# Group sums by VectorE over token-layout squares in place of TensorE matmuls, and a last store in two pieces

### What does this kernel compute?

```python
def group_norm_retention(X):                 # block A: 8 heads of width 16
    Y = (Q @ K.T * decay) @ V                # per head
    Yn = (Y - mean(Y)) / sqrt(var(Y) + eps)  # over the 16 columns of a head
    return silu(X @ W_G) * (Yn * weight + bias) @ W_O

def top_half_ffn(h):                         # both blocks end with it
    s = h @ w_router                         # 256 of 512 tokens are taken
    up = sigmoid(top(s)) * (gelu(h @ W1 + b1) @ W2 + b2)
    return h.at[top_tokens].add(up)

x = x + 0.5 * ffn(norm(x))                   # block A
x = x + group_norm_retention(norm(x))
x = x + 0.5 * ffn(norm(x))
x = x + 0.5 * top_half_ffn(norm(x))
x = x + retention_4_heads(norm(x))           # block B
x = x + 0.5 * top_half_ffn(norm(x))
```

### What does the change do?

The fillers and the orders of the turns (`WARM_STEPS`, `TURNS_TAKEN`) are replaced, 18 filler matmuls in place of 27 in the steps. `sums` is gone. `yturn` writes two banks and signals each half; ScalarE squares the turned halves (`ysq`), and VectorE reduces over the 16 columns of a head. The bias row is centred in `centre1`, ahead of the output weight of block A, and no longer at the start of `centre2`. In block B of both lanes the second half of the down-projection (`rest`) is split, three quarters of it before `down3`. The store of the last two tiles of the second lane is two stores.

```diff
-WARM_STEPS = {("turn", A, 0): 2, ("gturn", A, 0): 3, ("x2turn", A, 0): 2, ("hturn", A, 0): 3,
-              ("up0", A, 0): 1, ("turn", A, 1): 3, ("qk", A, 1): 1, ("carry", A, 1): 1,
-              ("hturn", A, 1): 1, ("turn", B, 0): 2, ("gturn", B, 0): 2, ("up0", B, 0): 5,
-              ("up0", B, 1): 1}
+WARM_STEPS = {("turn", A, 0): 2, ("gturn", A, 0): 3, ("wo", A, 0): 1, ("ffn2", A, 0): 2,
+              ("ffn2", A, 1): 1, ("turn", B, 0): 1, ("gturn", B, 0): 3, ("up0", B, 0): 5}
...
     "tensor": (
-               "ffn1 turn qk v g qturn kturn states scores0 scores1 carry attend0 attend1 sums yturn "
+               "ffn1 turn qk v g qturn kturn states scores0 scores1 carry attend0 attend1 yturn "
...
-               "up0 up1 row down0 up2 up3 down1 down2 down3 count rest"),
+               "up0 up1 row down0 up2 up3 down1 down2 rest0 down3 count rest1"),
...
+            for b, count, j in ((0, 1, slice(0, 2)), (0, 2, slice(2, 4)), (1, 1, slice(0, 2)), (1, 2, slice(2, 3)), (1, 3, slice(3, 4))):
+                wait(sp, "out", b, count)
+                sp.dma_start(out[b].rearrange("p (j n) -> p j n", j=NT)[:, j], yout[b][:, j]).then_inc(s["store", b], 16)
...
                 elif step == "yturn":
                     wait(pe, "yt", b, 1)
-                    turned(b, 2, yt[b][:].rearrange("p (j n) -> p j n", j=NT), "ytok")
-                elif step == "sums":
-
-                    wait(pe, "sq", b, 1)
-                    wait(pe, "yt", b, 1)
-                    pe.wait_ge(s["mask_in"], 16)
-                    for j in range(NT):
-                        mm = nc.tensor.matmul(bank(b, 0, j * H0, H0), sq[b][:, j * P:(j + 1) * P], heads_s, start=True,
-                                              stop=True, skip_group_check=True)
-                    mm.then_inc(s["sums", b], 1)
+                    for j in range(NT):
+                        mm = nc.tensor.transpose(bank(b, 2 + j // 2, j % 2 * P, P), yt[b][:, j * P:(j + 1) * P], ident)
+                        if j % 2:
+                            mm.then_inc(s["ytok", b], 1)
...
-                    nc.scalar.activation(chunks(sq[b][:, 0:S]), y, ACT.Square).then_inc(s["sq", b], 1)
                     nc.scalar.copy(chunks(yt[b][:]), y).then_inc(s["yt", b], 1)
+                elif step == "ysq":
+                    for half in range(2):
+                        wait(act, "ytok", b, half + 1)
+                        nc.scalar.activation(sq[b][:, 2 * half * P:2 * (half + 1) * P], bank(b, 2 + half, 0, 2 * P), ACT.Square) \
+                            .then_inc(s["sq", b], 1)
...
+                    act.wait_ge(s["mid_in"], 32)
+                    centre(browc[:], brow[:], "cent_mod", parts=1)
...
                 elif step == "heads" and blk == A:
 
-                    wait(dve, "sums", b, 1)
+                    for half in range(2):
+                        at = slice(half * NT * H0 // 2, (half + 1) * NT * H0 // 2)
+                        wait(dve, "sq", b, half + 1)
+                        ins = nc.vector.tensor_reduce(gve[b][:, at], sq[b][:, 2 * half * P:2 * (half + 1) * P]
+                                                      .rearrange("p (h e) -> p h e", e=E0), AX.X, ALU.add)
+                    ordered(ins)
...
-                            if j % 2:
+                            if j % 2 or b == 1 and j == 2:
                                 ins.then_inc(s["out", b], 1)
```

More of the change, by code:

```diff
@@ L68 @@
 TURNS_TAKEN = {
[L69 to L73, removed]
+    "tensor": ("00100101010101001000011100100111000000000101001010010111101111010110101000111110"
+               "1101110000000101000100111111111111"),
+    "vector": "0011000110010000010100011111001010110100110011001001110001111011110011",
+    "scalar": "0001100100011010011010001010010001010011010110110111011110010000100101111111",
+    "gpsimd": "001011000011110000111001011001001111",
 }
@@ L241, in _ @@
                 load(rot[1][:].rearrange("p a n -> p (a n)"), rot1_d, "rot1_in")
+            for b, count, j in ((0, 1, slice(0, 2)), (0, 2, slice(2, 4)), (1, 1, slice(0, 2)), (1, 2, slice(2, 3)), (1, 3, slice(3, 4))):
+                wait(sp, "out", b, count)
+                sp.dma_start(out[b].rearrange("p (j n) -> p j n", j=NT)[:, j], yout[b][:, j]).then_inc(s["store", b], 16)
             for b in range(LANES):
[L244 to L250, removed]
+                wait(sp, "store", b, 32 + 16 * b)
         @block.tensor
@@ L771, in _ @@
                     act.wait_ge(s["mid_in"], 32)
-                    centre(browc[:], brow[:], "cent_mod", parts=1)
                     for f in range(NF):
@@ L1090, in _ @@
                 elif step == "heads" and blk == A:
-                    wait(dve, "sums", b, 1)
+                    for half in range(2):
[4 more added lines that the diff above has]
+                    ordered(ins)
                     ln = ve_ret[b][:].rearrange("p (j a) -> p j a", a=1).to_broadcast((P, NT, H0))
                     nc.vector.scalar_tensor_tensor(gve[b][:].rearrange("p (j h) -> p j h", h=H0),
-                                                   bank(b, 0, 0, NT * H0).rearrange("p (j h) -> p j h", h=H0),
+                                                   gve[b][:].rearrange("p (j h) -> p j h", h=H0),
                                                    P ** 3 / (E0 * EPS), ln, ALU.mult, ALU.add).then_inc(s["gve", b], 1)
@@ L1111, in _ @@
                         at = slice(half * NT * H1 // 2, (half + 1) * NT * H1 // 2)
-                        wait(dve, "sq", b, 1 + half + 1)
+                        wait(dve, "sq", b, 2 + half + 1)
                         ordered(nc.vector.tensor_reduce(gve[b][:, at], sq[b][:, half * S:(half + 1) * S]
@@ L1118, in _ @@
                 elif step == "t2" and blk == A:
-                    wait(dve, "ytok", b, 1)
+                    wait(dve, "ytok", b, 2)
                     wait(dve, "gated", b, 1)
-                    nc.vector.tensor_tensor(t2[b][:, 0:S], bank(b, 2), gw[b][:].rearrange("p j n -> p (j n)"), ALU.mult) \
+                    wait(dve, "sq", b, 2)
+                    nc.vector.tensor_tensor(t2[b][:, 0:S].rearrange("p (a n) -> p a n", a=2), banks(b, 2, 2)
+                                            .rearrange("p (a n) -> p a n", a=2)[:, :, 0:2 * P],
+                                            gw[b][:].rearrange("p (a j) n -> p a (j n)", a=2), ALU.mult) \
                         .then_inc(s["t2", b], 1)
```

### What did one profiled run look like?

One profiled execution on the slowest core, in us unless ns is written; L12 is line 12 of the kernel. 1 busy time (PEld: TensorE's weight loads), 2 busy tenths in 40 slices (PEclk: granted clock), 3 DMA queues, 4 the chain that ended last, 5 costly groups with the idle time before them and its releaser, 6 DMA issues.

```text
span 119.9 us, 4221 instructions; the slowest of 8 cores (118.5 to 119.9 us)
## 1 busy us (share of the span) xinstructions
PE 111.4 (93%) x1715; PEld 88.0 (73%) x1715; DVE 83.4 (70%) x261; ACT 72.6 (61%) x245; POOL 49.4 (41%) x93
## 2 busy tenths in 40 slices
PE   5899999979789999999999999999969999999990
PEld 1358888867657785599987699898558866996690
DVE  6667998992496348977599509698568785775632
ACT  4046859927996673994939690609733392929500
POOL 5033372497088974002595002574624573060000
PEclk9999999999967999999999999999999999999998
DMA  3899998000000000000000000000000000002002
GB/s 81 178 240 382 263 305 314 27 5 5 5 0 8 0 5 0 0 5 0 0 0 0 11 0 0 5 5 0 0 0 5 5 0 0 5 0 87 0 3 87
DMA packets 2501, 6.12 MB, mean 51 GB/s; under 512 B 289, under 2 KB 1202, under 8 KB 2354
## 3 DMA queue, kind: packets, MB, share of 16 engines
q1 hardware_dynamic: 2450, 5.84, 16.5%
q10 hardware_dynamic: 32, 0.02, 0.1%
HBM read 5.33 MB, written 0.52 MB: 49 GB/s over the span
## 4 chain that ended last, share of the span: by engine, by line
PE 75%; DVE 8%; ACT 7%; issue 5%; DMA 3%; DVEq 0%; ACTq 0%
PE ps L393 12%; PE ps L380 9%; PE ps L274 7%; PE ps L403 6%; PE ps L265 5%; PE ps L373 3%; PE ps L559 3%; PE ps L531 3%; PE ps L284 3%; PE ps L326 3%; PE ps L349 3%; DMA lead<-in_lead 3%; PE ps L257 2%; PE ps L443 2%; DVE work L1013 2%
## 5 line engine op out<-in xcount | busy, mean ns | idle before, releaser
L403 PE MATMUL ps<-ones_b 128*128 128x512 bf16 x38 | 14.0, 474 | 1.3 <-POOL ones_b L858 1.3
L663 ACT ACTIVATE sq<-x 128x129 f32<-128x129 f32 x32 | 9.6, 308 | 4.9 <-DVE x L994 4.8
L844 POOL TENSOR_TENSOR rstd<-ve,mhalf 128x2 f32<-128x2 f32 x12 | 8.3, 704 | 9.0 <-ACT sq L663 8.9
L810 ACT ACTIVATE work<-ps,mid 128x512 f32<-128x512 f32 x16 | 10.6, 693 | 2.2 <-PE ps L380 1.4
L380 PE MATMUL ps<-xt,mid 128*128 128x512 f32 x24 | 11.8, 593 | 0.0
L853 POOL TENSOR_TENSOR um<-um 128x96 f32<-128x96 f32 (+1 forms) x4 | 2.0, 488 | 20.2 <-DVE um L1084 12.4
L626 ACT COPY xt<-ps 128x256 f32<-128x256 f32 x12 | 4.0, 379 | 9.1 <-PE ps L265 9.1
L1186 DVE SCALAR_TENSOR_TENSOR above<-ps,own,mid 128x512 bf16<-128x512 f32 (+3 forms) x16 | 7.8, 545 | 1.5 <-PE ps L573 1.5
L1013 DVE TENSOR_TENSOR work<-ps,masks 128x1024 f32<-128x1024 f32 (+1 forms) x8 | 7.3, 948 | 2.1 <-PE ps L326 2.1
L393 PE MATMUL ps<-w_c,work 128*128 128x129 f32 x64 | 8.6, 277 | 0.0
L393 PE MATMUL ps<-mid,work 128*128 128x128 f32 x64 | 8.6, 278 | 0.0
(11 more groups left out here) (202 smaller groups left out, 292.4 us busy)
## 6 DMA issues: line engine op xcount, KB each, us to landing
rot<-in_rot SPq DMA_DIRECT2D x2, 512.0 KB, 9.0
rot<-in_rot SPq DMA_DIRECT2D x1, 1024.0 KB, 14.5
mid<-in_mid SPq DMA_DIRECT2D x1, 834.0 KB
late<-in_late SPq DMA_DIRECT2D x1, 512.5 KB, 12.3
xin<-in_x SPq DMA_DIRECT2D x2, 256.0 KB, 5.1
xtin<-in_xt SPq DMA_DIRECT2D x2, 256.0 KB, 6.2
out_x<-xin SPq DMA_DIRECT2D x4, 128.0 KB, 1.7
w_qkvg<-in_wqkvg SPq DMA_DIRECT2D x1, 256.0 KB, 6.0
```

The source lines that it names most:

```text
L403: nc.tensor.matmul(bank(b, k), ones_b[:, 0:P], ones_b[:], start=True, stop=True)
L663: ins = nc.scalar.activation(sq[b][:, j * W:(j + 1) * W], src[b][:, j, 0:W], ACT.Square, accum_out=dst[b][:, j:j + 1])
L810: nc.scalar.activation(hid[b][:, f, :], bank(b, 2 - f % 2), ACT.Gelu_apprx_tanh, bias=b1_s[:, f:f + 1]).then_inc(s["act", b], 1)
L844: nc.gpsimd.tensor_tensor(rstd[b][:, at], ve[b][:, at], mhalf[:, at], ALU.pow).then_inc(s["rstd", b], 1)
```

### How long did it take before?

| what | value |
|---|---|
| measured times | 121.5, 121.87 and 128.59 us, median 121.87 us |
| profiled execution | 121.69 us, span of its slowest core 119.9 us |
| spans of the eight cores | 118.5 to 119.9 us |
| busy TensorE / VectorE / ScalarE / GpSimd | 111.4 / 83.4 / 72.6 / 49.4 us |
| share of the chain of waits on TensorE / VectorE / ScalarE | 75% / 8% / 7% |
| TensorE busy in 48 to 72 us | 23.99 of 24.00 us |
| granted TensorE clock in 30 to 33, 33 to 36, 36 to 39, 39 to 42 us | 1.00, 0.64, 0.79, 1.00 of full speed |

### What was expected?

The prediction took TensorE time to bound the kernel from 27 us to 117 us. From about 121.7 us, -1.0 - 0.5 + 0.6 + 0.2 = -0.7 gave 121.0 us, within 119.5 to 122.4.

### What happened to the run time?

Change in run time: +1.5%.

The changed kernel took 124.36 us (median of six, 122.64 to 125.18), the kernel before 121.54 us. In some executions the cores of one die ran at a lower clock; without these, which the medians include, the ratio is 1.0152, with a 95% interval of 1.0094 to 1.0211: the change made the kernel 1.5% slower. The profiled execution took 124.1 us.

A forecast was written before the change was run, and what follows sets the result against it.

The forecast's parts named there:

- the one on the first sequence: First sequence: nothing comes back, as sums end at 31.2 us but the next scores wait for ScalarE's copy, ending at 33.07 us.
- 0.2 us of ScalarE: First sequence: ScalarE, busy from 29 us on without a gap, gets some 0.2 us more to do.
- The slower way that was named: Second sequence's stretch without fillers: clock falls to 0.64, costing 1.1 us, plus 0.6 us longer tail and delayed squares: 123.0 us.
- The gain: Second sequence: 1.03 us back from the group sums taken off TensorE and 0.5 us from dropped fillers.
- TensorE is the limit for the second sequence: Second sequence: TensorE bounds it, the reciprocal roots having two microseconds to spare, so 1.03 us and 0.5 us come back.
- The end: Tail after the last down-projection: loses, entered in the sum as +0.6 us.
- the late count: Tail: count comes after all but 0.45 us of the last down-projection; VectorE ends at about 118.4 us, not 117.73.
- the smaller store: End of the kernel: the smaller last store gives perhaps 0.1 us back.

### Why was the prediction wrong?

**The main cause.** The change made the kernel slower because GpSimd's gate products for the second sequence now run while VectorE normalizes the first. ScalarE centres the bias row earlier and GpSimd's new order rounds it before it sums the second sequence's states, so the products begin at 33.1 to 34.9 us, by core, where they began at 35.2 to 36.6 us. VectorE operations of 0.42 us are then held to 1.1 to 1.5 us, once on every core and twice on some, and the slowest core sets the time. Two runs show it. With the products put back behind the bias row the kernel took 123.00 us where the unaltered change took 124.70 us on the same chip: a ratio of 1.0063 and not 1.0232 to the kernel before. (On another chip, with four cores at a clock of 0.81 in several stretches, the same edit took 124.58 us, beside 122.53 us for the kernel before, and decided nothing.) And with the early bias row alone, in the kernel before, the ratio was 1.0141, with an operation of 0.42 us held to 1.37 us on all eight cores.

The Trainium skill, "SBUF — State Buffer", section "SBUF: two separate sides", says of the port pair that VectorE and GpSimd share that it "is an **exclusive lock**, not a bandwidth split": of a VectorE operation with two inputs in SBUF and a GpSimd operation that reads SBUF, the one that starts first has the pair for its whole length, and the other waits. The trace agrees: on one of the two slowest cores the held multiplication ended at 35.86 us, behind a product that ran from 34.32 to 35.58 us.

**Where it failed.** The step that failed is the one on the first sequence. The prediction said that nothing comes back there, and that nothing is lost beyond 0.2 us of ScalarE. It followed TensorE, ScalarE and VectorE, and gave the moved bias row and GpSimd no term, without a reason. It did not ask what GpSimd would start earlier once the row was out of its way. The runs showed a loss of 1.4% in its place, from the moved row alone.

**What a held operation cost.** The wait of about 1 us is not the whole price, and one held operation need not cost anything. With the early bias row alone, in the kernel before, the stretch from the second sequence's scores to the first up-projection took 13.8 us, and not 13.0 to 13.2 us, on the four cores whose clock stayed at 1.00 over 36 to 42 us, and 15.1 to 15.3 us on the four whose clock fell to half there: about 0.8 us for the wait, and 1.4 us more where the clock fell. In the changed kernel the six cores with one held operation took 12.3 to 12.6 us over this stretch, no longer than with the products put back behind the bias row (12.9 to 13.6 us); the two cores with two took 15.2 us, about 2.7 us more. In a second profile of it the six cores with one took 12.3 to 14.1 us, and the clock was at half for longer on the slower of them. On core 5, one of the two slowest, TensorE waited 1.5 and 1.3 us at the turn to the output projection, and the clock was 0.59 over 38 to 41 us, that is, at half for most of it, on work that others wait for: the output projection took 1.93 us there and 1.12 us on a core with one held operation. The Trainium skill, "TensorE: Matmul & The Clock Gate", section "What's actually happening", says that "the default state is throttled, and activity releases the throttle". The trace agrees as far as it goes: TensorE was busy for 0.44 us of the 3 us from 35 to 38 us, just before that fall.

**The slower way that was named.** The prediction gave 123.0 us if the missing fillers let the clock fall in the second sequence's stretch, with a longer end and delayed squares; the terms it names, 1.1, 0.6 and 0.2 us on 121.7 us, add up to 123.6 us, and it does not say what it takes off. The clock did fall, on all eight cores where four showed a fall at that place before, but the fillers were not the remedy: with the old fillers in the changed kernel the ratio was 1.0404, and the clock still fell on every core. With the products put back it also fell on every core, at a ratio of 1.0063.

**The gain was near the forecast in sum, and that is luck.** It was forecast at 1.5 us, all of it in the second sequence, less 0.2 us. From the first feed-forward matmul to the last up-projection the six cores with one held operation took 98.5 to 99.2 us, where the kernel before took 99.6 to 100.9 us: about 1.1 us. But about half of it came ahead of the second sequence's scores (23.9 to 24.6 us, not 24.4 to 25.5 us), where nothing was forecast. From those scores to the first up-projection another 0.5 us was won, and from there to the second one 0.5 us was lost on all eight cores (17.2 us, not 16.7 us). That TensorE is the limit for the second sequence no longer held once the group sums and fillers were gone: on all eight cores it waits there for ScalarE, 0.68 us ahead of the turn back to tokens, 0.34 us ahead of the first up-projection and 0.47 us ahead of a down-projection, 1.5 us in all, where it had not waited before.

**The end was undersized.** The forecast was 0.7 us lost by the late count and 0.1 us won by the smaller store. The first was about right: the last update ended 1.34 us after TensorE, not 0.65 us. The store's sign was wrong: the span ended 2.5 to 2.9 us after the last update, not 2.2 us. The last store, now of 64 KB, landed 1.65 to 1.77 us after its issue, and that of 128 KB before in 1.69 to 1.72 us; and on core 5 it was issued 0.40 us behind the last update, not 0.03 us, as three issues of 0.33 to 0.45 us stood in a row on SyncE. With the second sequence's end put back, besides the products behind the bias row, the span ended 11.25 us after the last up-projection's start and not 12.2 us; the time went from 123.00 to 122.12 us, and the ratio from 1.0063 to 1.0029, with intervals that overlap. The first sequence's split is another matter: undone, it opened a wait of 1.3 us.

**What stays open.** With the products behind the bias row again and that end, 0.3% is still lost. In that kernel's profiled execution the two slowest cores, of 120.3 and 120.0 us, took 18.9 and 18.7 us from the first to the second up-projection, and the six others 17.2 us; on these two the clock was 0.56 over 45 to 48 us, and 1.00 on the fastest core, which ended 2.5 us before the slowest. Just before that place TensorE waited 1.8 us for ScalarE's copy on the slowest core, and 1.4 us on the fastest. That these falls are the remaining 0.3% was not tried by a run.

### What carries over to other kernels?

When a small task moves off an engine's list, look at what that engine does next, when, and which engine's operations it will meet there; here a row of one partition, rounded early, let products of 1.3 us collide with operations that TensorE waited for. Read the spans of all cores and not one core's profile: a start that came 0.1 us before or 0.2 us behind another decided which cores lost 2.7 us, and the time is that of the unluckiest. A piece of TensorE's work may be worth something as the filler of a wait in one sequence and cost something in the other, so each place of a repeated edit is to be costed by itself.

### What did the runs show of the hardware?

- VectorE and GpSimd held each other. VectorE's operation of 0.42 us on two inputs in SBUF took up to 1.54 us under GpSimd's product in the changed kernel; where VectorE's came first, the product took 1.45 to 1.55 us, not 1.27 us.
- VectorE's masking of the scores, which reads one input from PSUM and one from SBUF, was not held: on core 6 of the changed kernel it took 1.22 us from 36.9 us on, all of it under a product. Operations of half the size took 0.69 us from 75.6 us on, with GpSimd idle, and 0.69 us from 89.6 us on, with GpSimd at work for 0.62 us of it.
- A store of 64 KB landed no sooner than one of 128 KB: 1.65 to 1.77 us for the last of the changed kernel, by core, and 1.69 to 1.72 us for the last of the kernel before.
- A fall of the granted clock to half cost what stood on the chain under it: 1.4 us behind a held operation (15.2 us, not 13.8 us, from scores to up-projection), and nothing seen on core 6, where the matmuls under it were followed by a wait for VectorE.
